# A fused graph-attention, linear-attention and int8 layer on one core: column maxima from a transposed copy, scales through DRAM, softmax sums on ScalarE

## The chip, the core and the metric

One core of a Trainium2 chip runs the whole kernel in one launch. The metric is the device time of an execution in microseconds; the profile's span runs from the first to the last instruction and is a little shorter. TensorE (PE) multiplies matrices, VectorE (DVE) and ScalarE (ACT) do elementwise work, GpSimd (POOL) issues some of the transfers, SyncE (SP) the rest.

## The reference, cut to what matters

96 nodes with 1024 features. A layer norm feeds two branches whose sums are added to x; a third branch with int8-like quantisation is added at the end.

```python
xn = _layernorm(x)
# graph attention: 16 heads of 64, mask from 3072 edges
q = xn @ wq.T + bq;  k = xn @ wk.T + bk;  v = xn @ wv.T + bv
q2, k2, v2 = q @ wiq.T + biq, k @ wik.T + bik, v @ wiv.T + biv
scores = einsum('hnd,hmd->hnm', q2, k2) * scale + mask[None]
gnn = einsum('hnm,hmd->hnd', softmax(scores), v2) @ wo.T + bo
# linear attention and a small feed-forward (mix)
mq, mk, mv = layer_norm(xn, g1, be1) @ qkv_w + qkv_b
y  = linear_attention(elu(mq)+1, elu(mk)+1, mv) @ out_w + out_b
y1 = xn + y
mix = y1 + gelu(layer_norm(y1, g2, be2) @ w1 + b1) @ w2 + b2
x1 = x + gnn + mix
# quantised product: rhs is 1024 x 1024, one scale per column
rhs_scale = max(abs(rhs), axis=0) / 127
q_rhs = clip(round(rhs / rhs_scale), -127, 127)
out = x1 + (q_lhs @ q_rhs) * lhs_scale * rhs_scale
```

## The kernel before

The weights stream from HBM in 45 chunks of 1 MB through a ring of five buffers. SP issues chunk c + 5 as soon as TensorE has signalled chunk c done (`chunk_done`, L239). Products follow one another in a fixed order: q, mk, mq, mv, k, q2, ow, k2, v, v2, w12, wo. Two kinds exist. `project_T` (q, mq, k, q2, k2, v; L838) multiplies plain fp32, 16 matmuls of 96 columns per 128 output features. `project_rows` (mk, mv, ow, v2, wo; L869) splits each weight unit of 128 rows into a high and a low half in fp32r: ScalarE copies the high half (`high_weights`, L329), VectorE subtracts it from the weight (`low_weights`, L491), and TensorE runs three products per unit (L862 to L864). Units are numbered 0 to 39, eight for each of mk, mv, ow, v2, wo; six of them fit into `w_hi` and `w_lo`.

Each engine has one hand-written instruction order and semaphores between engines, so that every instruction waits for all that stand before it on its own engine.

On VectorE the order is: first layer norm, edge keys, one-hot matrices of the edges' nodes (`src_hot` L557, `dst_val` L558), then low halves of mk mixed with the search for duplicate edges (L570, three rounds), the multiply of `dst_val` with the edge codes (L587), low halves of mv, the mask, and `max_rhs(0)`. Then follow the linear attention's numerators, `max_rhs(1)`, `scale_rhs(0)`, `y_low` (L681, for which it waits until TensorE has transposed `y_rows`), low_weights(16, 24) for ow, `scale_rhs(1)`, `y1_rows` (L689), layer norm 2, `max_rhs(2)`, the affine transform of layer norm 2 (`ln2T`), `max_rhs(3)`, `scale_rhs(2)`, and the softmax of four groups of four heads: `shift_scores` (scale and mask L703, max L707, subtract L709) and `normalise` (sum L717, reciprocal L719, multiply L721). Then low_weights(24, 26), low_values(1), low_weights(26, 28), copies of the turned probabilities (L742) between low_weights(28, 32), `scale_rhs(3)`, low_weights(32, 34) and the copy `v2_rows_b` (L747).

rhs is handled in four chunks of 256 columns by two buffers `rhs_stage`. `max_rhs` (L637) reduces each chunk over its eight row blocks, POOL reduces over the partitions (L289, L300), and `scale_rhs` (L642) makes scale and reciprocal for 256 columns in all 128 partitions, multiplies (L652) and clips (L655). ScalarE's `round_rhs` (L342) rounds with two passes into `rhs_q`, after which POOL loads the next chunk into that buffer (L293). The quantised product stands at the very end (L1077).

ScalarE's part of the softmax is one exp per group (L414). TensorE multiplies the scores between the first and the second chunk of v (L993), starts v2 with units 24 to 27, turns the probabilities (L1004), goes on with units 28 to 31, then w1, the product of probabilities and values (L1032), w2 and wo. Before ow it transposes `y_rows` (L855), then runs the last chunk of q2. In the middle of k2 it transposes the rows of layer norm 2.

Of the kernel before, what the change touches and what calls it, by code (L numbers as in the profile page):

```python
# [84 lines left out]
def build(nc, x, weights, rhs, cols, row_vectors, edge_cols, edge_rows, etw, out):  # L85
    assert CHUNKS % RING == 0
    with ExitStack() as ctx:
# [81 lines left out]
        mvb_rows = rscale[0:N, :]  # L169
# [82 lines left out]
        def _(pool):  # L252
# [57 lines left out]
        def _(act):  # L310
# [39 lines left out]
            deviation(0)  # L350
            act.wait_ge(ev("xn_tr"), 1)
# [42 lines left out]
            round_rhs(0)  # L394
# [25 lines left out]
            high_weights(24, 28)  # L420
# [12 lines left out]
            round_rhs(2)  # L433
# [12 lines left out]
            round_rhs(3)  # L446
# [8 lines left out]
        def _(dve):  # L455
# [66 lines left out]
            layer_norm(0, x_rows[:, :], xn_rows[:, :], "x_loaded", (16, 16))  # L522
# [35 lines left out]
            V.tensor_tensor(dst_val, iota_c, spread(edst, N), ALU.is_equal).then_inc(ev("dst_hot"), 1)  # L558
# [27 lines left out]
            dve.wait_ge(ev("dst_hot"), 1)  # L586
# [549 lines left out]
```

## Time and profile before

| | |
|---|---|
| device time, median of three runs | 203.83 us (201.19 to 205.7) |
| device time of the profiled execution | 201.06 us |
| its span | 199.3 us |
| busy: PE, weight loads, DVE, ACT, POOL | 178.8, 162.0, 157.1, 92.9, 17.9 us |
| mean granted TensorE clock | 0.973 of full speed |
| moved by DMA | 54.83 MB, mean 275 GB/s |

Busy times overlap, so they don't add up to the span. What an engine's work is worth depends on whether another engine waits for it; that is told by the waits and by the order in time.

### The profile page before, as it was taken

The page shows a single profiled execution, that of the slowest core. Times are in us where ns is not written, and L with a number is a line of the kernel's source. Part 1 is how long each engine was busy: PE and PEld are TensorE (multiplying, and loading weights), DVE is VectorE, ACT ScalarE, POOL GpSimd, SP SyncE. Part 2 cuts the span into 40 slices and gives each one's busy share as a digit, 9 for nine tenths or more (in the row PEclk, how much of TensorE's full clock was granted, in tenths as well). Part 3 has the DMA queues.
Part 4 walks back from the last instruction along what each step waited for, and adds up shares of the span by engine and source line. Part 5 has one row for each costly group of instructions (what it writes and reads, how often), then busy time and mean ns, then how long its engine had stood idle before and what let it go on. Part 6 is the DMA issues. An engine that isn't in the chain of part 4 may idle for free.

```text
span 199.3 us, 3418 instructions
## 1 busy us (share of the span) xinstructions
PE 178.8 (90%) x1341; PEld 162.0 (81%) x1342; DVE 157.1 (79%) x259; ACT 92.9 (47%) x141; POOL 17.9 (9%) x29
## 2 busy tenths in 40 slices
PE   7699999999897999999999979999649890999993
PEld 7598976989685999999988969999647680799663
DVE  2789998459999659940699949999983999697874
ACT  2296656046831021272890470404490898569100
POOL 4007100000140030110000022200000000000002
PEclk9999999999999999999999999999988998599999
DMA  5999999998889999889879989996743874000002
GB/s 152 418 429 418 266 330 418 336 416 344 307 266 403 421 326 418 353 334 349 340 279 381 390 316 291 349 363 214 256 194 94 330 243 178 0 0 3 0 0 79
DMA packets 8705, 54.83 MB, mean 275 GB/s; under 512 B 1362, under 2 KB 1746, under 8 KB 2418
## 3 DMA queue, kind: packets, MB, share of 16 engines
q1 hardware_dynamic: 7296, 48.02, 62.8%
q0 software_dynamic: 1024, 5.77, 9.9%
q10 hardware_dynamic: 372, 0.85, 1.6%
q8 instruction: 10, 0.16, 0.3%
q14 instruction: 3, 0.02, 0.0%
HBM read 53.85 MB, written 0.39 MB: 272 GB/s over the span
## 4 chain that ended last, share of the span: by engine, by line
PE 42%; DVE 39%; ACT 10%; issue 6%; DMA 2%; ACTq 0%; DVEq 0%
PE bank L846 18%; DVE w_lo L496 10%; PE bank L862 5%; PE bank L864 5%; PE bank L863 4%; ACT w_hi L340 4%; DVE ramax L639 4%; DVE junk L570 3%; PE bank L1067 3%; DVE rhs_stage L652 2%; ACT rhs_stage L346 2%; DVE rinv L650 2%; PE bank L1039 2%; DMA x_rows<-x_in 2%; DVE rhs_stage L558 1%
## 5 line engine op out<-in xcount | busy, mean ns | idle before, releaser
L496 DVE TENSOR_TENSOR w_lo<-ring,w_hi 128x1024 fp32r<-128x1024 f32 (+2 forms) x41 | 46.9, 1192 | 1.8 <-ACT w_hi L340 1.6
L340 ACT ACTIVATE w_hi<-ring 128x1024 fp32r<-128x1024 f32 (+2 forms) x41 | 40.2, 1032 | 11.3 <-DMA ring<-weights 8.8
L846 PE MATMUL bank<-xnT,ring 128*128 128x96 f32 x384 | 44.2, 275 | 0.3 <-ACT xnT L352 0.3
L846 PEld LDWEIGHTS bank<-xnT,ring 128*128 128x128 f32 x384 | 43.5, 192 | 1.0 <-ACT xnT L352 0.4
L862 PE MATMUL bank<-w_hi,y_parts 128*128 128x512 f32 x48 | 19.4, 404 | 2.7 <-DVE w_lo L496 2.7
L862 PE MATMUL bank<-w_hi,v_parts 128*128 128x256 f32 (+1 forms) x48 | 16.5, 343 | 5.1 <-DVE w_lo L496 5.1
L864 PE MATMUL bank<-w_hi,y_parts 128*128 128x512 f32 x48 | 18.7, 390 | 0.0
L863 PE MATMUL bank<-w_lo,y_parts 128*128 128x512 f32 x48 | 18.7, 390 | 0.0
L864 PE MATMUL bank<-w_hi,v_parts 128*128 128x256 f32 (+1 forms) x48 | 15.9, 332 | 0.0
L863 PE MATMUL bank<-w_lo,v_parts 128*128 128x256 f32 (+1 forms) x48 | 15.8, 330 | 0.0
L846 PEld LDWEIGHTS bank<-lnT,ring 128*128 128x128 f32 x128 | 14.5, 192 | 0.5 <-issue 0.4
L862 PEld LDWEIGHTS bank<-w_hi,v_parts 128*128 128x128 f32 x48 | 9.5, 199 | 6.5 <-issue 5.4
L846 PE MATMUL bank<-qT,ring 128*128 128x96 f32 x128 | 14.8, 275 | 0.0
L639 DVE TENSOR_REDUCE ramax<-rhs_stage 128x256 f32<-128x2048 f32 x4 | 14.7, 3687 | 0.0
L846 PE MATMUL bank<-lnT,ring 128*128 128x96 f32 x128 | 14.7, 275 | 0.0
L846 PE MATMUL bank<-kT,ring 128*128 128x96 f32 x128 | 14.6, 275 | 0.0
L846 PEld LDWEIGHTS bank<-kT,ring 128*128 128x128 f32 x128 | 14.5, 192 | 0.1
L846 PEld LDWEIGHTS bank<-qT,ring 128*128 128x128 f32 x128 | 14.5, 192 | 0.0
L862 PEld LDWEIGHTS bank<-w_hi,y_parts 128*128 128x128 f32 x48 | 9.0, 188 | 5.7 <-DVE w_lo L496 3.0
L346 ACT ACTIVATE rhs_stage<-rhs_stage 128x2048 f32<-128x2048 f32 x4 | 7.6, 1908 | 8.8 <-DVE rhs_stage L655 8.8
L570 DVE SCALAR_TENSOR_TENSOR junk<-bank,keyc,upper 128x128 f32<-128x128 f32 x24 | 8.4, 350 | 3.3 <-PE bank L884 2.3
L864 PEld LDWEIGHTS bank<-w_hi,y_parts 128*128 128x128 f32 x48 | 9.0, 188 | 2.0
(186 smaller groups left out, 252.3 us busy)
## 6 DMA issues: line engine op xcount, KB each, us to landing
ring<-weights SPq DMA_DIRECT2D x45, 1024.0 KB, 6.3
rhs_stage<-rhs POOLq DMA_DIRECT2D x4, 1024.0 KB, 7.8
x_rows<-row_vectors POOLq DMA_DIRECT2D x2, 384.0 KB, 14.5
x_rows<-x_in SPq DMA_DIRECT2D x1, 384.0 KB, 3.3
xn_rows<-row_vectors POOLq DMA_DIRECT2D x1, 384.0 KB, 8.4
rhs_stage<-row_vectors ACTq DMA_DIRECT2D x1, 384.0 KB, 8.7
rscale<-row_vectors ACTq DMA_DIRECT2D x1, 384.0 KB, 5.5
x_rows<-ln_rows POOLq DMA_DIRECT2D x1, 384.0 KB, 10.4
```

The lines of the kernel that those rows point to most:

```text
L340: A.activation(w_hi[:, u % PART_BUFS, cs], unit(u)[:, cs], ACT.Copy).then_inc(ev("w_high"), 1)
L346: A.activation(st, st, ACT.Copy, bias=ROUND).then_inc(ev("rhs_magic"), 1)
L496: V.tensor_tensor(w_lo[:, u % PART_BUFS, cs], unit(u)[:, cs], w_hi[:, u % PART_BUFS, cs], ALU.subtract).then_inc(ev("w_low"), 1)
L570: V.scalar_tensor_tensor(junk[:, :], bank[b][:, (c % TPB) * P:(c % TPB + 1) * P], keyc[:, c:c + 1], upper[:, :], ALU.is_equal, ALU.mult, a ...
L639: V.tensor_reduce(ramax[:, c % 2, :], rhs_stage[:, c % 2, :].rearrange("p (k n) -> p n k", k=KT), AX.X, ALU.max, apply_absolute_value=True ...
L650: V.reciprocal(rinv[:, c % 2, :], sc).then_inc(ev("rhs_inv"), 1)
L652: V.tensor_tensor(st, st, rinv[:, c % 2, :].unsqueeze(1).to_broadcast([P, KT, 256]), ALU.mult)\
L846: ins = T.matmul(tiles(banks[j // TPB])[:, j % TPB, :], slot(w, q)[:, ((j % 2) * KT + k) * P:((j % 2) * KT + k + 1) * P], src[:, k, :], st ...
L862: T.matmul(out, parts[:, k, 0, :], w_high, start=first, stop=False, skip_group_check=True)
L863: T.matmul(out, parts[:, k, 0, :], w_low, start=False, stop=False, skip_group_check=True)
L864: return T.matmul(out, parts[:, k, 1, :], w_high, start=False, stop=last, skip_group_check=True)
L1067: T.matmul(bank[5][:, :], rhs_q[:, 0, 0:P], rhs_q[:, 0, 0:HALF], start=True, stop=True)
```

## The change

- A second copy of rhs, `rhs_cols`, is passed in transposed, so that partition p holds the columns 8p to 8p + 7 (two of them in each of four chunks). `max_rhs` reduces contiguous rows of it and gives 8 maxima per partition; no reduction over partitions is left. rhs is thus loaded twice, 4 MB each time. `scale_columns` makes 8 scales and 8 reciprocals per partition, POOL stores them in DRAM and loads them back broadcast to all partitions (`rinv`, 128 rows) and to 96 (`rscale`). max_rhs(2) and (3) and scale_columns stand between `y_low` and low_weights(16, 24).
- `scale_rhs` is only the multiply. Clipping comes after the rounding, on bf16 (`clip_rhs`). The four scale and round steps move: scale_rhs(0) and (1) behind low_weights(16, 24), (2) behind layer norm 2, (3) behind `ln2T`.
- Softmax: VectorE negates the maximum; ScalarE applies it as the bias of the exp, head by head, and sums with its accumulator. The subtract and the sum on VectorE go. High and low halves of units 24 to 27 are put between the groups.
- `dst_val` is written by 24 two-step tensor_scalars after the duplicates are known, in place of L558 and L587.
- Head: x is loaded in two halves, the first weight chunk too, and cols and etw are loaded from ScalarE's queue.

```diff
-            sp.dma_start(x_rows[:, :], x).then_inc(ev("x_loaded"), 16)
-            sp.dma_start(cols_sb[:, :], cols).then_inc(ev("cols_loaded"), 16)
-            sp.dma_start(etw_sb[:, :], etw).then_inc(ev("etw_loaded"), 16)
+            for h in range(2):
+                cs = slice(h * HALF, (h + 1) * HALF)
+                sp.dma_start(x_rows[:, cs], x[:, cs]).then_inc(ev(f"x_loaded{h}"), 16)
+            sp.dma_start(ring[:, 0, 0:D], weights[0][:, 0:D]).then_inc(ev("first_half"), 16)
+            sp.dma_start(ring[:, 0, D:CHUNK], weights[0][:, D:CHUNK]).then_inc(ev("slot_full0"), 16)
...
# POOL
+            for c in range(2, 4):
+                pool.wait_ge(ev("rhs_amax"), c - 1)
+                pool.dma_start(rhs_stage[:, c % 2, :], rhs_cols[c]).then_inc(ev(f"rhs_full{c % 2}"), 16)
             for c in range(2):
-                pool.wait_ge(ev("rhs_pmax"), c + 1)
-                pool.partition_all_reduce(ramax[:, c % 2, :], ramax[:, c % 2, :], P,
-                                          bass.bass_isa.ReduceOp.max).then_inc(ev("rhs_amax"), 1)
...
+                pool.wait_ge(ev("rhs_amax"), c + 3)
+                pool.dma_start(rhs_stage[:, c, :], rhs[c]).then_inc(ev(f"rhs_full{c}"), 16)
+
+            pool.wait_ge(ev("rhs_scale"), 2)
+            pool.dma_start(rhs_scales.rearrange("t (p j) -> p t j", p=P), rsc8[:, :, :]).then_inc(ev("scales_stored"), 16)
+            pool.wait_ge(ev("scales_stored"), 16)
+            pool.dma_start(rinv[:, :], rhs_scales[1:2, :].to_broadcast([P, D])).then_inc(ev("rinv_rows"), 16)
+            pool.dma_start(rscale[:, :], rhs_scales[0:1, :].to_broadcast([N, D])).then_inc(ev("rscale_rows"), 16)
+
+            pool.wait_ge(ev("rhs_rounded"), 1)
+            pool.dma_start(rhs_stage[:, 0, :], rhs[2]).then_inc(ev("rhs_full0"), 16)
             pool.wait_ge(ev("y1_rows"), 2)
             pool.wait_ge(ev("base"), 32)
             pool.dma_start(base_rows[:, :], y1_rows[:, :], accum_op=ALU.add).then_inc(ev("base"), 16)
...
+            pool.wait_ge(ev("rhs_rounded"), 2)
+            pool.dma_start(rhs_stage[:, 1, :], rhs[3]).then_inc(ev("rhs_full1"), 16)
# ScalarE
             deviation(0)
+            act.dma_start(cols_sb[:, :], cols).then_inc(ev("cols_loaded"), 16)
+            act.dma_start(etw_sb[:, :], etw).then_inc(ev("etw_loaded"), 16)
...
             for g in range(4):
-                act.wait_ge(ev("scores_shifted"), g + 1)
-                hs = group_heads(g)
-                pg = probs[:, hs[0]:hs[-1] + 1:2, :]
-                A.activation(pg, pg, ACT.Exp).then_inc(ev("probs_exp"), 1)
+                act.wait_ge(ev("scores_max"), g + 1)
+                for i, h in enumerate(group_heads(g)):
+                    c = 4 * g + i
+                    ins = A.activation(probs[:, h, :], probs[:, h, :], ACT.Exp, bias=nmax[:, c:c + 1],
+                                       accum_out=ssum[:, c:c + 1])
+                ins.then_inc(ev("probs_exp"), 1)
...
+                    high_weights(24, 25)
+                if g == 2:
+                    high_weights(25, 26)
+            high_weights(26, 28)
# VectorE
-            V.tensor_tensor(dst_val, iota_c, spread(edst, N), ALU.is_equal).then_inc(ev("dst_hot"), 1)
...
-            V.tensor_tensor(dst_val, dst_val, spread(code[:, :], N), ALU.mult).then_inc(ev("dst_val"), 1)
+            for c in range(EC):
+                ins = V.tensor_scalar(dst_val[:, c, :], node_iota[:, :], edst[:, c:c + 1], code[:, c:c + 1],
+                                      ALU.is_equal, ALU.mult)
+            ins.then_inc(ev("dst_val"), 1)
...
+                V.tensor_reduce(ramax[:, js], rhs_stage[:, c % 2, :].rearrange("p (j k) -> p j k", j=2),
+                                AX.X, ALU.max, apply_absolute_value=True).then_inc(ev("rhs_amax"), 1)
...
+            def scale_columns():
+
+                dve.wait_ge(ev("rhs_amax"), 4)
+                V.tensor_scalar(rsc8[:, 0, :], ramax[:, :], ABSMAX_FLOOR, 1.0 / INT8_MAX, ALU.max, ALU.mult)\
+                    .then_inc(ev("rhs_scale"), 1)
+                dve.wait_ge(ev("rhs_scale"), 1)
+                V.reciprocal(rsc8[:, 1, :], rsc8[:, 0, :]).then_inc(ev("rhs_scale"), 1)
...
+                dve.wait_ge(ev(f"rhs_full{c % 2}"), 16 * (c // 2 + 3))
+                dve.wait_ge(ev("rinv_rows"), 16)
+                V.tensor_tensor(st, st, rinv[:, c * QUARTER:(c + 1) * QUARTER].unsqueeze(1).to_broadcast([P, KT, QUARTER]),
+                                ALU.mult).then_inc(ev("rhs_scaled"), 1)
...
+                dve.wait_ge(ev("rhs_rounded"), c + 1)
+                V.tensor_scalar(rhs_q[:, c, :], rhs_q[:, c, :], INT8_MAX, -INT8_MAX, ALU.min, ALU.max)\
+                    .then_inc(ev("rhs_clipped"), 1)
...
+            max_rhs(2)
+            max_rhs(3)
+            scale_columns()
             low_weights(16, 24)
+            scale_rhs(0)
             scale_rhs(1)
...
+            clip_rhs(0)
+            scale_rhs(2)
             affine_T((2, 3), ln2T, "g2", "be2", "ln2_tr", "ln2T")
-            max_rhs(3)
-            scale_rhs(2)
+            clip_rhs(1)
+            scale_rhs(3)
```

## Rows read from the trace of the kernel before

**Rows 1.** The page's first part: busy time, share of the span, instructions.

```profile
PE 178.8 (90%) x1341; PEld 162.0 (81%) x1342; DVE 157.1 (79%) x259; ACT 92.9 (47%) x141; POOL 17.9 (9%) x29
```

**Rows 2.** Busy time by stage: stretch, length, engines, then clock, DMA share, GB/s.

```profile
66.50:99.00 32.50, 32.50 (x296) 32.50 (x295) 20.69 (x23) 11.48 (x23) 3.48 (x3) 1.00 0.95 365
142.70:147.00 4.30, 0.04 (x1) 0.02 (x1) 4.16 (x10) 4.23 (x6) 0.00 (x0) 1.00 0.83 305
147.00:154.30 7.30, 7.29 (x26) 5.81 (x27) 3.83 (x4) 2.46 (x7) 0.00 (x0) 0.77 0.21 59
```

**Rows 3.** Who TensorE waited for: us in total, times, longest.

```profile
PE bank L862 <- DVE w_lo L496: 7.8, 5, 4.3
```

**Rows 4.** VectorE in order of time, head and edge mask: start, duration, instruction.

```profile
4.17 1.28 DVE L459 BATCH_NORM_STATS2 stats<-x_rows 96x6 f32<-96x512 f32 x2 [2.70 <-DMA x_rows<-x_in]
...
17.15 4.17 DVE L558 TENSOR_TENSOR rhs_stage<-node_iota,edge_f 128x2304 bf16<-128x2304 f32 x1
...
47.58 2.56 DVE L587 TENSOR_TENSOR rhs_stage<-rhs_stage,code 128x2304 bf16<-128x2304 bf16 x1
...
58.24 0.20 DVE L597 TENSOR_SCALAR kT<-ident 96x96 f32<-96x96 f32 x1
58.35 0.20 DVE L598 TENSOR_SCALAR kT<-ident 96x96 f32<-96x96 f32 x1
```

**Rows 5.** In order of time around ow and k2: VectorE, then TensorE.

```profile
95.89 1.02 DVE L681 TENSOR_TENSOR y_parts<-bank,y_parts 128x384 fp32r<-128x384 f32 x2 [6.15 <-ACT y_parts L399]
97.22 9.34 DVE L496 TENSOR_TENSOR w_lo<-ring,w_hi 128x1024 fp32r<-128x1024 f32 x8 [0.30 <-ACT w_hi L340]
...
99.02 0.49 PE L862 MATMUL bank<-w_hi,y_parts 128*128 128x512 f32 x1
...
110.04 7.28 PE L846 MATMUL bank<-kT,ring 128*128 128x96 f32 x64
118.72 0.88 PE L855 MATMUL bank<-ident,xn_rows 96*128 96x96 f32 x8 [1.40 <-DVE xn_rows L477]
...
126.58 3.74 PE L846 MATMUL bank<-xnT,ring 128*128 128x96 f32 x32
```

**Rows 6.** Groups of instructions by form: busy us, mean ns, idle time before them.

```profile
L639 DVE TENSOR_REDUCE ramax<-rhs_stage 128x256 f32<-128x2048 f32 x4 | 14.7, 3687 | 0.0
...
L652 DVE TENSOR_TENSOR rhs_stage<-rhs_stage,rinv 128x2048 f32<-128x2048 f32 x4 | 9.2, 2292 | 0.1
...
L346 ACT ACTIVATE rhs_stage<-rhs_stage 128x2048 f32<-128x2048 f32 x4 | 7.6, 1908 | 8.8 <-DVE rhs_stage L655 8.8
...
L325 ACT ACTIVATE mqT<-bank,cols_sb 128x96 f32<-128x96 f32 x16 | 4.1, 343 | 3.6 <-PE bank L846 3.6
...
L707 DVE TENSOR_REDUCE smax<-kvz 96x4 f32<-96x384 f32 x4 | 2.2, 549 | 0.1
...
L414 ACT ACTIVATE kvz<-kvz 96x384 f32<-96x384 f32 x4 | 2.1, 523 | 10.6 <-DVE kvz L709 10.6
...
L618 DVE TENSOR_SCALAR kT<-kT,wmask 96x96 f32<-96x96 f32 x4 | 1.1, 266 | 0.1
```

**Rows 7.** POOL's transfers, issued at 57.0, then between 85 and 120: us to landing.

```profile
rhs_stage<-rhs POOLq DMA_DIRECT2D x1, 1024.0 KB, 9.5
...
rhs_stage<-rhs POOLq DMA_DIRECT2D x2, 1024.0 KB, 5.6
x_rows<-ln_rows POOLq DMA_DIRECT2D x1, 384.0 KB, 10.4
```

**Rows 8.** In order of time: softmax's start, w_hi 32 and 33, v2_rows_b.

```profile
133.58 0.55 DVE L703 SCALAR_TENSOR_TENSOR kvz<-bank,mask 96x384 f32<-96x384 f32 x1
...
163.89 1.99 ACT L340 ACTIVATE w_hi<-ring 128x1024 fp32r<-128x1024 f32 x2
...
168.20 0.68 DVE L747 COPY late<-bank 96x512 f32<-96x512 f32 x1
```

**Rows 9.** TensorE in order of time, a matmul of v2 after the idle stretch.

```profile
149.20 0.63 PE L862 MATMUL bank<-w_hi,v_parts 128*128 128x512 f32 x1
```

More of the change, by code:

```diff
@@ L82, with build @@
 NCOLS = COL_B1 + 1
-def build(nc, x, weights, rhs, cols, row_vectors, edge_cols, edge_rows, etw, out):
+def build(nc, x, weights, rhs, rhs_cols, cols, row_vectors, edge_cols, edge_rows, etw, out):
     assert CHUNKS % RING == 0
@@ L152, in build @@
         lscale = sb("lscale", [N, 4])
-        ramax = sb("ramax", [P, 2, 256])
-        rinv = sb("rinv", [P, 2, 256])
-        rscale = sb("rscale", [P, D])
+        ramax = sb("ramax", [P, KT])
+        rsc8 = sb("rsc8", [P, 2, KT])
+        rinv = sb("rinv", [P, D])
+        rscale = sb("rscale", [N, D])
+        rhs_scales = nc.dram_tensor("rhs_scales", (2, D), F32, kind="Internal").ap()
         q8T = sb("q8T", [P, KT, N], BF16)
@@ L168, in build @@
         y1_rows = kf_rows
-        mvb_rows = rscale[0:N, :]
+        mvb_rows = rscale[:, :]
         ediag, far, esum, ecodef, absent, mtmp, ecode_bits = (kT[0:N, i, :] for i in range(7))
@@ L646, in scale_rhs @@
-                sc = rscale[:, c * 256:(c + 1) * 256]
-                V.tensor_scalar(sc, ramax[:, c % 2, :], ABSMAX_FLOOR, 1.0 / INT8_MAX, ALU.max, ALU.mult)\
-                    .then_inc(ev("rhs_scale"), 1)
-                dve.wait_ge(ev("rhs_scale"), c + 1)
-                V.reciprocal(rinv[:, c % 2, :], sc).then_inc(ev("rhs_inv"), 1)
-                dve.wait_ge(ev("rhs_inv"), c + 1)
-                V.tensor_tensor(st, st, rinv[:, c % 2, :].unsqueeze(1).to_broadcast([P, KT, 256]), ALU.mult)\
-                    .then_inc(ev("rhs_div"), 1)
@@ L664, in _ @@
             max_rhs(1)
-            scale_rhs(0)
             for b, (j0, j1) in enumerate(PAIRS):
@@ L708, in shift_scores @@
                 dve.wait_ge(ev("smax"), g + 1)
-                V.tensor_tensor(pg, pg, spread(mx, N), ALU.subtract).then_inc(ev("scores_shifted"), 1)
+                V.tensor_scalar(nmax[:, 4 * g:4 * g + 4], mx, -1.0, None, ALU.mult).then_inc(ev("scores_max"), 1)
             def normalise(g):
@@ L730, in _ @@
             shift_scores(0)
-            for g in range(1, 4):
-                shift_scores(g)
-                normalise(g - 1)
+            shift_scores(1)
+            normalise(0)
+            shift_scores(2)
+            normalise(1)
+            low_weights(24, 25)
+            shift_scores(3)
             low_values(0)
+            normalise(2)
+            low_weights(25, 26)
             normalise(3)
-            low_weights(24, 26)
+            low_weights(26, 27)
             low_values(1)
-            low_weights(26, 28)
+            low_weights(27, 28)
             for g in (0, 2):
@@ L743, in _ @@
                 low_weights(28 + g, 30 + g)
-            scale_rhs(3)
+            clip_rhs(2)
+            clip_rhs(3)
             low_weights(32, 34)
@@ L816, in _ @@
             dve.wait_ge(ev("ls"), 1)
-            V.tensor_scalar(xl_rows[:, :], rscale[0:N, :], ls, None, ALU.mult).then_inc(ev("scales"), 1)
+            V.tensor_scalar(xl_rows[:, :], rscale[:, :], ls, None, ALU.mult).then_inc(ev("scales"), 1)
             dve.wait_ge(ev("scales"), 1)
```

54 lines of the change are left out of this document (23 added, 31 removed).

## The prediction

> **What bounds the kernel now.** I read the page's busy shares first, then a table by stage, then who TensorE waited for, then VectorE's order of work around each wait. TensorE is busy 90% of the span and its weight loads 81% [rows 1], so only its idle time and its slow stretches can be won. From 66.5 to 99.0 us it has no gap [rows 2]: work taken from VectorE there is worth nothing. It waited 7.8 us in five places for low halves of weights (w_lo, from VectorE), 4.3 of it in one [rows 3]. That one is 142.7 to 147.0, where VectorE works through the softmax, 4.16 us busy of 4.30; in the 7.3 us behind it the granted clock is 0.77 [rows 2], so 23% of them, 1.7 us, are lost. The softmax costs about 6 us on the path. Two other places are VectorE's too: the edge mask ahead of the mv product, and layer norm 2, for which TensorE waits 1.4 us at 118.7 [rows 5].
>
> The profiled execution took 201.06 us, its span 199.3: 1.7 us lie around the span. The median of the three runs is 203.83, 1.4% above it. I work out a difference on the span and add it to both. About 2% is what a measurement of this kernel can tell from no change.
>
> **Head in halves.** Two statistics, 1.28 us together, start when all of x has landed [rows 4]. With x in two loads the first runs while the second half lands: -0.65 us. The cols and etw loads now cost ScalarE two issues in an idle stretch; if cols lands a microsecond late, lnT moves, whose low parts TensorE needs only at 24: nothing.
>
> **Edge mask.** L558 (4.17 us) goes [rows 4]. VectorE gets earlier to the first mk units, but these wait for weights too; I count -0.15, so the last keys come at -0.8. The 2.56 us multiply L587 [rows 4] becomes 24 tensor_scalars of 96 columns. One with a pointer takes 0.27 us [rows 6], and independent ones without start 0.11 apart [rows 4]. Bounds: 24 x 0.11 = 2.6 and 24 x 0.27 = 6.4. I take 0.18 (they don't wait for one another, but read two pointers): 4.4, so +1.9. It is on the path, since low_weights(8, 14), queued behind it, already keeps TensorE waiting. Sum at 66.5: +1.1 us, carried by the gapless stretch to 99.0.
>
> **The maxima, now ahead of the ow weights.** The old reduce reads 2048 elements with a stride of 256 and takes 3.69 us; a contiguous one of 384 takes 0.549, and a multiply over 2048 takes 2.29 [rows 6]. I take 2.3, near the multiply of the same length; upper bound 3.69, if the layout changes nothing, lower 2.0. Two of the four lie in slack. The other two stand between y_low and low_weights(16, 24), with scale_columns behind them (two tiny operations, 0.45). y_low ends at 96.9, the first low half starts at 97.2, TensorE starts ow at 99.0 [rows 5]. The insert is 2 x 2.3 + 0.45 = 5.05; slack of 0.6 and a wait of 0.3 absorb 0.9: TensorE stands idle 4.1 us where it never did. After the idle 4.3 us its matmuls took 0.63 [rows 9], and units 24 to 27 took 7.3 us [rows 2] where four of ow's eight units take 11.0 / 2 = 5.5 [rows 5]; I charge the same 1.7 us again. Start of ow 99.0 + 1.1 + 4.1 = 104.2, end 104.2 + 11.0 + 1.7 = 116.9, that is +6.9 against 110.0 [rows 5].
>
> **Scales through DRAM.** Gone are POOL's partition reductions (in slack) and VectorE's 256-column scales and reciprocals. Added: y_low ends at 98.0, the maxima at 102.6, the scales at 103.1. POOL has issued rhs[0] (100.3) and rhs[1] (102.6); behind them in its queue stand the store of the scales, a wait for it, then rinv (512 KB) and rscale (384 KB). A 1 MB load landed 5.6 us after its issue (two of them), but 9.5 us at 57.0 [rows 7]. Store complete at 102.6 + 5.6 + 1 = 109.2, or 113.1; the broadcast, half as large, 5 to 5.5. So rinv arrives at R = 114.2 to 118.6; I take 115, since 5.6 was seen wherever VectorE was quiet. Queued behind it on VectorE: scale_rhs(0) and (1), 2.3 each, y1_rows, layer norm 2; TensorE's second half of k2 waits for the norm. Two adds, statistics, deviation and scaling take 4.1: R + 8.7 = 123.7. TensorE ends k2's first half at 116.9 + 7.1 = 124.0, so the old wait of 1.4 us is gone. The rest of k2 took 126.6 - 118.7 = 7.9 [rows 5]: 131.9.
>
> *A rule on it.* The load with 9.5 us was issued at 57.0, and VectorE went on to fp32 tensor_scalars from 58.24 [rows 4, 7]. The Trainium skill, "SBUF — State Buffer", section "Who interferes with whom", says that VectorE in a two-port mode (tensor_scalar, copies) blocks GpSimd, which then can't write descriptors, while a tensor_tensor takes only the read side. The 9.5 us agree with its first half. By it the train of low_weights tensor_tensors over the rinv issue is harmless and R is 114 to 115; were every train to block, R would be near 118.
>
> **Chunks 2 and 3 of rhs.** round(0), two passes of 1.91 [rows 6], ends at R + 2.3 + 3.8 = R + 6.1 and releases rhs[2], landed R + 12.1. scale_rhs(2), which now stands before affine_T, ends R + 14.4, affine_T R + 16.6 = 131.6: covered by k2, v starts at 131.9. round(1) ends R + 11.5 and releases rhs[3], behind the y1 accumulation in POOL's queue (10.4 us [rows 7], R + 6.7 to R + 17.1): landed R + 20. scale_rhs(3) ends R + 22.3 = 137.3, where shift_scores(0) starts; before, 133.6 [rows 8].
>
> **Softmax.** VectorE loses a subtract and a sum per group, each about the 0.549 of the max, for a tiny negate. ScalarE's four exps of 0.523 [rows 6] become sixteen with an accumulator. A 96-column activation takes 0.34 [rows 6] and overlaps its neighbour; the accumulator's read isn't in the trace. Bounds 0.26 and 0.6 each; I take 0.45, 1.8 a group. w_hi 24 and 25 (1.0 each [rows 8]) now stand between groups. From 137.3: exp 0 and 1 end 140.4 and 142.2; first vT and its high half 143.8; w_hi 24 144.8; exp 2 146.6; w_hi 25 147.6; exp 3 149.4; w_hi 26 and 27 151.5; second vT 153.0; on VectorE low_values(1) and low 27 154.7. TensorE took 142.7 - 126.6 = 16.1 for v with the scores: 148.0, starts v2 at once, and is through unit 27 (1.4) at 156.1. Before, that was at 154.3: +1.8. The idle 4.3 and the slow clock's 1.7 us are gone here, but paid at 99.
>
> **After it.** scale_rhs(3) becomes two clips on bf16, so VectorE is free early; then ScalarE gates, whose w_hi 32 and 33 still come at 163.9 to 165.9, and v2_rows_b, at 168.2 before [rows 8], starts about 167.2: -0.95. The wo product and the tail keep their order: 0. DMA gains 4 MB of rhs_cols and 0.9 of broadcasts; the load share is 0.95 between 66.5 and 99.0 [rows 2], yet TensorE never waits for weights there, five chunks being in flight: 0.
>
> Sum: +1.8 - 0.95 = +0.9 us. 201.06 becomes 201.9, the median 204.7.
>
> **Rivals.** *Forecast*, 0.40: 204.7, with its own range 202.5 to 206.5.
> *Slower*, 0.28: R comes late, a serial chain of transfers. From 115 on affine_T and shift_scores follow it one for one. It decides at R = 118.2: +3.2 + 0.9 = +4.1, over 2%. For it: 9.5 us was seen, and a reduce of 3.69 would move R by 2.8. R = 119.5 gives +5.4: 209.2. Against it: 5.6.
> *Faster*, 0.20: the exps cost near 0.26 each. Then TensorE alone bounds v2: 148.0 + 4 x 1.37 = 153.5 for 156.1 (-2.6); with dst_val pieces at 0.11 another -1.8, and a clock that holds at 99 lets R's lower end count, -0.8: 204.7 - 5.2 = 199.5. It decides at -4.1 from 203.8, 199.7.
> *The change does nothing that counts*, 0.12: the new stall and the old one exchange exactly, 203.8.
> So faster 0.20, same 0.52, slower 0.28. The range reaches from the faster case to the slower: 199.5 to 209.5.
>
> **What would show it.** A wait of TensorE for w_lo of about 4 us between 99 and 105 and a clock below 1.0 behind it; reduces near 2.3; VectorE idle at about 112 to 115, released by rinv's DMA; no idle of TensorE over 2 us from 140 to 150; exps near 0.45. I am wrong if ow starts without a wait, if VectorE waits for rinv over 5 us, or if dst_val takes under 3 us.

## The result and the profile after

| | before | after |
|---|---|---|
| median | 203.57 us of 4 runs (201.19 to 205.7) | 213.44 us of 4 runs (211.85 to 215.27) |
| ratio of times | | 1.050, 95% interval 1.033 to 1.067 |
| profiled execution, its span | 201.06, 199.3 us | 215.27, 213.5 us |
| moved by DMA | 54.83 MB | 59.96 MB |

The change makes the kernel slower by about 5%. The 204.7 us of the prediction is 8.7 us short, and the result lies above its range. Medians and ranges, here and below, take all executions of a kernel, the ratios only those within about 1.5% of its fastest, before and after. The profiled execution after is 14.2 us longer than the one before by span, where the other three are 10.8 to 13.6 longer (spans 210.1 to 212.9); differences read from the trace are therefore a little large, those between whole kernels go by the ratios.

The page's first part, against [rows 1]:

```profile
PE 187.1 (88%) x1342; PEld 168.9 (79%) x1342; DVE 137.2 (64%) x271; ACT 96.9 (45%) x169; POOL 15.9 (7%) x32
```

VectorE has lost 20 us of work, and the kernel takes 14 us longer: its share was never the limit. TensorE's own work has grown by 8.3 us with one matmul more in the records. That is slow clock, seen in the windows of the kernel after (the columns of [rows 2]):

```profile
66.50:104.50 38.00, 38.00 (x320) 36.85 (x318) 16.19 (x26) 8.58 (x22) 1.08 (x2) 1.00 1.02 400
104.50:108.40 3.90, 0.16 (x2) 0.02 (x1) 3.83 (x6) 3.77 (x8) 1.78 (x3) 0.78 0.81 305
108.40:121.80 13.40, 13.39 (x48) 10.86 (x49) 7.81 (x7) 2.12 (x2) 1.07 (x2) 0.81 0.89 345
144.40:151.40 7.00, 6.99 (x34) 6.89 (x36) 2.86 (x2) 3.93 (x6) 0.00 (x0) 0.53 0.38 156
```

ow's 48 matmuls, six for each of its eight units (third line), took 13.4 us, 11.0 before [rows 5]; v's first chunk with the start of the scores (fourth) took 7.0 us at a clock of 0.53, about the lower of the two levels, where that chunk alone took 3.74 before [rows 5]. Both stand behind a wait. Who TensorE waited for, against [rows 3]:

```profile
PE bank L900 <- DVE w_lo L511: 10.1, 5, 4.3
PE bank L893 <- DVE xn_rows L492: 4.8, 2, 3.0
...
PE bank L884 <- DVE yT L503: 2.6, 1, 2.6
```

And the kernel after in order of time: first VectorE, then POOL's issues, then TensorE.

```profile
48.53 5.85 DVE L601 TENSOR_SCALAR rhs_stage<-node_iota,edge_f,code 128x96 bf16<-128x96 f32 x24
...
101.32 1.02 DVE L705 TENSOR_TENSOR y_parts<-bank,y_parts 128x384 fp32r<-128x384 f32 x2 [6.15 <-ACT y_parts L408]
102.26 4.47 DVE L657 TENSOR_REDUCE ramax<-rhs_stage 128x2 f32<-128x2048 f32 x2
...
123.25 4.49 DVE L673 TENSOR_TENSOR rhs_stage<-rhs_stage,rinv 128x2048 f32<-128x2048 f32 x2 [7.04 <-DMA rinv<-rhs_scales]
...
139.94 2.29 DVE L673 TENSOR_TENSOR rhs_stage<-rhs_stage,rinv 128x2048 f32<-128x2048 f32 x1 [7.27 <-DMA rhs_stage<-rhs]
...
107.54 0.74 POOL L298 DMA_DIRECT2D rhs_scales<-rsc  x1
116.36 0.56 POOL L300 DMA_DIRECT2D rinv<-rhs_scales  x1 [8.08 <-DMA rhs_scales<-rsc]
...
129.72 0.54 POOL L304 DMA_DIRECT2D rhs_stage<-rhs  x1 [12.28 <-ACT rhs_q L356]
...
56.87 0.76 PE L900 MATMUL bank<-w_hi,y_parts 128*128 128x512 f32 x1 [4.29 <-DVE w_lo L511]
57.43 0.63 PE L901 MATMUL bank<-w_lo,y_parts 128*128 128x512 f32 x1
...
108.41 0.77 PE L900 MATMUL bank<-w_hi,y_parts 128*128 128x512 f32 x1 [3.74 <-DVE w_lo L511]
...
132.13 0.88 PE L893 MATMUL bank<-ident,xn_rows 96*128 96x96 f32 x8 [3.04 <-DVE xn_rows L492]
132.84 8.94 PE L884 MATMUL bank<-kT,ring 128*128 128x96 f32 x64
144.41 5.86 PE L884 MATMUL bank<-xnT,ring 128*128 128x96 f32 x26 [2.63 <-DVE yT L503]
```

The way to 14 us, each time after less its time before: VectorE's y_low +5.4 us (101.32 for 95.89 [rows 5]), ow's first product +9.4, the transposes of layer norm 2 in k2 +13.4, v's start +17.8. So four stalls of TensorE add up, with the slow matmuls behind them: at mv (56.87), at ow (108.41), at the layer norm, behind which the second half of k2 took 8.94 us for 7.3 before, and at yT. The slow chunk of v makes it +21.1 at the scores. Until the probabilities are turned (169.95 for 154.15) 5.3 of that come back: 3.0 in the softmax itself, which takes 17.6 us from its first shift (152.33) to the turn where it took 20.6 from 133.58 [rows 8], and 2.3 because VectorE starts it 1.0 us after the scores begin, where it came 3.3 us after them behind scale_rhs(2). The rest of the kernel gives back 1.6.

### The profile page after: what moved, and what is told of

It reads as the page before. It is cut to its first block, busy times and chain, and to the rows that moved or that the text cites. A ratio compares the mean times of both kernels' runs of the same rounds, so it can differ in the third digit from the quotient of the medians.

```text
span 213.5 us, 3463 instructions
## 1 busy us (share of the span) xinstructions
PE 187.1 (88%) x1342; PEld 168.9 (79%) x1342; DVE 137.2 (64%) x271; ACT 96.9 (45%) x169; POOL 15.9 (7%) x32
## 2 busy tenths in 40 slices
DMA packets 9826, 59.96 MB, mean 281 GB/s; under 512 B 1506, under 2 KB 1906, under 8 KB 3154
## 4 chain that ended last, share of the span: by engine, by line
PE 48%; DMA 17%; DVE 14%; issue 10%; ACT 9%; POOL 1%; SPq 0%; ACTq 0%; DVEq 0%; POOLq 0%
PE bank L884 24%; DMA ring<-weights 6%; PE bank L900 5%; DMA rhs_stage<-rhs 5%; PE bank L902 5%; PE bank L901 5%; DMA rhs_scales<-rsc 4%; ACT w_hi L348 3%; DVE rhs_stage L601 3%; PE bank L1105 2%; DVE ramax L657 2%; ACT kvz L425 2%; DMA x_rows<-x_in 2%; DVE w_lo L511 2%; DVE junk L584 1%
## 5 line engine op out<-in xcount | busy, mean ns | idle before, releaser
L884 PE MATMUL bank<-xnT,ring 128*128 128x96 f32 x384 | 47.4, 287 | 2.9 <-DVE yT L503 2.6
L884 PEld LDWEIGHTS bank<-xnT,ring 128*128 128x128 f32 x384 | 46.6, 203 | 3.8 <-DVE yT L503 2.8
L900 PE MATMUL bank<-w_hi,y_parts 128*128 128x512 f32 x48 | 21.4, 447 | 8.7 <-DVE w_lo L511 8.7
L901 PE MATMUL bank<-w_lo,y_parts 128*128 128x512 f32 x48 | 20.6, 430 | 0.0
L902 PE MATMUL bank<-w_hi,y_parts 128*128 128x512 f32 x48 | 20.6, 429 | 0.0
L900 PEld LDWEIGHTS bank<-w_hi,y_parts 128*128 128x128 f32 x48 | 10.2, 212 | 12.2 <-issue 8.7
L673 DVE TENSOR_TENSOR rhs_stage<-rhs_stage,rinv 128x2048 f32<-128x2048 f32 x4 | 9.1, 2290 | 15.4 <-DMA rhs_stage<-rhs 8.4
L900 PE MATMUL bank<-w_hi,v_parts 128*128 128x256 f32 (+1 forms) x48 | 15.9, 331 | 1.4 <-DVE w_lo L511 1.4
L884 PE MATMUL bank<-kT,ring 128*128 128x96 f32 x128 | 16.2, 293 | 0.0
L884 PEld LDWEIGHTS bank<-kT,ring 128*128 128x128 f32 x128 | 16.2, 210 | 0.1
L902 PE MATMUL bank<-w_hi,v_parts 128*128 128x256 f32 (+1 forms) x48 | 15.3, 319 | 0.0
L884 PE MATMUL bank<-qT,ring 128*128 128x96 f32 x128 | 14.8, 275 | 0.0
L902 PEld LDWEIGHTS bank<-w_hi,y_parts 128*128 128x128 f32 x48 | 10.1, 211 | 2.4
L901 PEld LDWEIGHTS bank<-w_lo,y_parts 128*128 128x128 f32 x48 | 10.2, 212 | 2.0
## 6 DMA issues: line engine op xcount, KB each, us to landing
xn_rows<-row_vectors POOLq DMA_DIRECT2D x1, 384.0 KB, 12.7
```

What stands on the lines that cost most here:

```text
L673: V.tensor_tensor(st, st, rinv[:, c * QUARTER:(c + 1) * QUARTER].unsqueeze(1).to_broadcast([P, KT, QUARTER]), ALU.mult).then_inc(ev("rhs_s ...
L884: ins = T.matmul(tiles(banks[j // TPB])[:, j % TPB, :], slot(w, q)[:, ((j % 2) * KT + k) * P:((j % 2) * KT + k + 1) * P], src[:, k, :], st ...
L900: T.matmul(out, parts[:, k, 0, :], w_high, start=first, stop=False, skip_group_check=True)
L901: T.matmul(out, parts[:, k, 0, :], w_low, start=False, stop=False, skip_group_check=True)
L902: return T.matmul(out, parts[:, k, 1, :], w_high, start=False, stop=last, skip_group_check=True)
```

## The experiments

In each, only the edit named differs from the kernel it starts from. "The base" of the later ones is e3: the changed kernel with the old edge mask and with max_rhs(2), max_rhs(3) and scale_columns ahead of y_low. Four groups of runs were timed, each with its own runs of the kernel before: e1, e2, e3, e5; then e6, e7, e8, e10; then e9, e12, e13, e14; then e15, e16.

**e1, the old edge mask in the changed kernel.**

```diff
+ V.tensor_tensor(dst_val, iota_c, spread(edst, N), ALU.is_equal)        # behind src_hot
- for c in range(EC): V.tensor_scalar(dst_val[:, c, :], node_iota, edst[:, c:c+1], code[:, c:c+1], ...)
+ V.tensor_tensor(dst_val, dst_val, spread(code[:, :], N), ALU.mult)
```

> The changed kernel with the edge mask's matrix made the old way: one one-hot compare ahead and one 2.56 us multiply, in place of 24 tensor_scalars that took 5.85 us. Theory A (VectorE's order sets the time, and each delay passes down the chain): the 3.3 us come off the path and TensorE's wait ahead of mv shrinks from 4.3 to about 1, so its clock stays high there: another 1.5 us. In all -4 to -5 us, about 207.5 us. Theory B (the serial transfers of rhs behind y_low set the time whatever comes before): what is saved ahead is lost in the wait for transfers, -1 us or less.

Measured 208.18 us (205.88 to 209.82), ratio 1.023 (1.013 to 1.032), against 1.050 for the whole change. Who TensorE waited for in it:

```profile
PE bank L899 <- DVE w_lo L511: 8.5, 6, 3.7
...
PE bank L892 <- DVE xn_rows L492: 2.5, 2, 1.5
PE bank L883 <- DVE yT L503: 1.6, 1, 1.6
```

The 4.3 us wait at mv is gone, the 3.7 at ow stays. TensorE starts k at 67.49 instead of 71.74: the new mask costs 4.25 us of trace, of which 3.3 are VectorE's (5.85 for 2.56 us [rows 4]) and 1 is the clock behind the wait, where matmuls took 0.63 (57.43 above). With the old mask k still starts 1.2 us later than in the kernel before (66.31).

**e2, the maxima ahead of y_low in the changed kernel; e3, both.**

```diff
+ max_rhs(2); max_rhs(3); scale_columns()      # ahead of y_low
  y_low
- max_rhs(2); max_rhs(3); scale_columns()
  low_weights(16, 24)
```

> The changed kernel with max_rhs(2), max_rhs(3) and scale_columns ahead of y_low, in the 6.1 us in which VectorE waits for ScalarE, and low_weights(16, 24) straight behind y_low. Theory A: TensorE's 3.7 us wait ahead of ow goes, and the slow clock behind it (2.4 us); the scales are made 5 us earlier, so rinv arrives before the ow product ends. About -7 us, near 205. Theory B: only the 5 us by which rinv comes earlier count, -5 us, and TensorE's wait moves to layer norm 2.

> Both edits of the two kernels before it together. Theory A: the gains add, -11 to -12 us, about 201, a little faster than the kernel before. Theory B: the sum is smaller than the parts, since the transfers of rhs[2] and rhs[3] then bind: 205 or more.

Measured: e2 210.06 us, ratio 1.037 (1.032 to 1.042); e3 204.52 us, ratio 1.014 (1.006 to 1.023). Who TensorE waited for in e3:

```profile
PE bank L892 <- DVE xn_rows L492: 7.5, 2, 6.7
PE bank L899 <- DVE w_lo L511: 5.4, 6, 1.2
```

VectorE of e3 in order of time, then POOL's issues:

```profile
90.57 4.46 DVE L656 TENSOR_REDUCE ramax<-rhs_stage 128x2 f32<-128x2048 f32 x2
95.06 0.17 DVE L662 TENSOR_SCALAR rsc<-ramax 128x8 f32<-128x8 f32 x1
...
117.17 4.49 DVE L672 TENSOR_TENSOR rhs_stage<-rhs_stage,rinv 128x2048 f32<-128x2048 f32 x2 [6.94 <-DMA rinv<-rhs_scales]
...
95.84 0.74 POOL L298 DMA_DIRECT2D rhs_scales<-rsc  x1
108.13 0.55 POOL L300 DMA_DIRECT2D rinv<-rhs_scales  x1 [11.54 <-DMA rhs_scales<-rsc]
```

The stall at ow has gone, but the rest of the gain was not there to take: scales that are ready at 95.5 let the first scale_rhs start at 117.17, 21.7 us later, where the changed kernel took 16.1 (107.2 to 123.25). TensorE now waits 6.7 us at the layer norm, which stands behind scale_rhs(0) and (1) on VectorE, and the second half of k2 takes 10.0 us behind that wait. In e2 the same stretch took 22.9 us (99.3 to 122.15), and TensorE waited 6.8 us at the layer norm: the wait moved there, as its second theory had it, and less was gained than either theory said; 1.037 against 1.050 of the changed kernel is no difference that the two intervals would show. In e3 ScalarE's last two high halves for ow waited 3.0 us for a chunk of weights, which cost TensorE 0.8 us.

**e5, the changed kernel without the way through DRAM.** `rinv` is loaded early from another input of the same kind of shape, so it holds no reciprocals; store and `rscale` stay.

```diff
- pool.dma_start(rinv, rhs_scales[1:2, :].to_broadcast([P, D]))      # behind the store
+ pool.dma_start(rinv, row_vectors[4][0:1, :].to_broadcast([P, D]))  # ahead of rhs_cols[0]
```

> The changed kernel, where rinv is filled early from another input (its values are not the reciprocals, so the quantised product is wrong in value); the store of the scales and the broadcast of rscale stay. This takes the round trip through DRAM off scale_rhs(0). Theory A: VectorE's 7.0 us wait for rinv goes; rhs[0] and rhs[1] have landed by then, rounding and the load of rhs[2] start 6 us earlier, so TensorE's waits of 3.0 (layer norm 2) and 2.6 us (ln2T) and the slow clock behind them shrink: -6 to -8 us. Rival: rhs[2]'s transfer is slow because of the weight chunks beside it, not because it starts late; then only the first wait goes, -2 to -3 us.

Measured 207.72 us, ratio 1.026 (1.019 to 1.032), against 1.050. The wait for the layer norm is 0.9 us in all, that for yT is gone. The late rinv is worth 2.4%, about 5 us, by ratios from two groups of runs whose intervals all but touch (1.019 to 1.032, and 1.033 to 1.067).

**e6, the store and both broadcasts ahead of rhs[0] and rhs[1] in POOL's queue; e7, the three issued by ScalarE instead of POOL; e8, e7 with layer norm 2 ahead of scale_rhs(0).** All from the base.

```diff
 # e6, POOL
- rhs[0], rhs[1]; store; wait; rinv; rscale
+ store; wait; rinv; rscale; rhs[0], rhs[1]
 # e7, ScalarE
+ store                     # ahead of y_high
+ wait; rinv; rscale        # behind high_weights(16, 20)
 # e8, VectorE behind low_weights(16, 24); scale_rhs(2) and (3) go behind the softmax
- scale_rhs(0); scale_rhs(1); y1_rows; layer_norm(2); clip_rhs(0); scale_rhs(2); affine_T; ...
+ y1_rows; layer_norm(2); scale_rhs(0); affine_T; scale_rhs(1); clip_rhs(0); ...
```

> e3_both, and POOL issues the store of the scales, the wait for it and both broadcasts ahead of the loads of rhs[0] and rhs[1]. In e3 the store took 12.3 us to land and the broadcast 8.5. Theory A (the store is slow because it stands behind 2 MB on POOL's own queue): it lands in about 3 us, rinv arrives before 106, VectorE's 6.9 us wait for rinv goes, TensorE's 6.7 us wait for layer norm 2 shrinks to under 2; rhs[0] and rhs[1] land near 110, in time. 199 to 200 us. Rival B (the store and the broadcast are slow because of the weight chunks on the other queue, or because VectorE's train keeps POOL from writing descriptors): they stay over 8 us each, the time stays near 204.

> e3_both, and the store of the scales and both broadcasts are issued from ScalarE's queue instead of POOL's, so they stand behind nothing of POOL's and need no descriptors from POOL. Rhs[0] and rhs[1] stay where they were on POOL. Theory A: as e6_order, about 199 to 200 us; ScalarE may lose up to a microsecond waiting for the store. If POOL's descriptors were the cause and not the order, this is faster than e6_order by more than 2 us.

> e7_actq, and VectorE does y1_rows and layer norm 2 before any scale_rhs, affine_T before scale_rhs(1), and scale_rhs(2) and (3) after the softmax; ScalarE's roundings move accordingly. No wait for a transfer of rhs stands ahead of anything TensorE needs. Theory A: TensorE's waits at layer norm 2 and ln2T fall to about 1 us together: 196 to 198 us, faster than the kernel before by 2 to 3%. Rival: VectorE's and ScalarE's work, put later, delays v2's low halves by as much, and the time is that of e7.

Measured: e6 206.22 us, ratio 1.018 (0.982 to 1.053); e7 204.92 us, 1.016 (0.995 to 1.038); e8 207.52 us (203.78 to 208.87), without a ratio. None of them is a gain over e3 that these runs could tell. In order of time e6 shows

```profile
95.34 0.73 POOL L294 DMA_DIRECT2D rhs_scales<-rsc  x1 [16.12 <-DVE rsc L665]
100.55 0.55 POOL L296 DMA_DIRECT2D rinv<-rhs_scales  x1 [4.48 <-DMA rhs_scales<-rsc]
...
116.63 2.29 DVE L672 TENSOR_TENSOR rhs_stage<-rhs_stage,rinv 128x2048 f32<-128x2048 f32 x1 [9.58 <-DMA rhs_stage<-rhs]
```

and e7

```profile
95.58 0.39 ACTq L402 DMA_DIRECT2D rhs_scales<-rsc  x1
...
108.89 0.36 ACTq L408 DMA_DIRECT2D rinv<-rhs_scales  x1
...
117.10 4.50 DVE L672 TENSOR_TENSOR rhs_stage<-rhs_stage,rinv 128x2048 f32<-128x2048 f32 x2 [0.68 <-DMA rinv<-rhs_scales]
```

In e6 the small store is quick (5 us for 12), and now it is rhs[0], issued behind it, that comes late: first scale_rhs at 116.63. In e7 the scales have a queue of their own, and it starts at 117.10, when rinv lands; ow's low halves had held VectorE until 116.4 anyway. Three orders, one time for the first scale_rhs; in e6 the second had to wait for rhs[1] until 121.61. e7 also pays on ScalarE, whose high halves for ow stand behind its wait for the store: TensorE waited 7.3 us there in one piece. e8 keeps that wait (7.4 us), so it says nothing on the layer norm's order alone; what it was made for stays open.

**e13, three of the four rhs_cols loads left out of the base; e15, rhs[0] and rhs[1] left out of it.** All other work stays.

```diff
 # e13: all four maxima read the first copy
- rhs_cols[1], rhs_cols[2], rhs_cols[3]        # rhs[0] and rhs[1] both behind the fourth maximum
 # e15: scale_rhs(0) and (1) work on what the stage holds
- rhs[0], rhs[1]
```

> The edge mask as before, maxima ahead of y_low, and three of the four rhs_cols loads left out (all four maxima read the first one, so the values are wrong; 3 MB less traffic, the rest of the work unchanged). Theory A (contention: the 4 MB of extra loads put the weight ring behind, so that DMA share stays at 1.0 from 66 to 125 us and every transfer of the scale chain waits in it): store complete 6 us or less after its issue instead of 11.5, rinv about 6 us after that, VectorE's wait for rinv gone or under 2 us, TensorE's wait for layer norm 2 under 2 us: 200 us. Theory B (the chain is slow in itself, behind the two 1 MB loads issued just ahead of it): store 11 us, rinv 8, layer norm wait above 5: 204.5 us, as with the four loads.

> The edge mask as before, maxima ahead of y_low, and the loads of rhs[0] and rhs[1] left out (scale_rhs(0) and (1) work on what the stage holds, so the values are wrong; 2 MB less between the maxima and rinv, the rest of the work unchanged). Theory A (the 21 us from the scales to the first scale_rhs are the time that the DMA engines need for rhs[0], rhs[1], the broadcasts and the weights of that stretch): without the 2 MB the store completes within 6 us instead of 12, rinv 7 us after that, R 13 to 14 us after the scales instead of 21, no wait of TensorE for layer norm 2 over 2 us, 198.5 to 201 us. Theory B (a small store and a broadcast are slow in themselves while the weights stream): store 10 us or more, R 19 or more, 204.5 us.

Measured: e13 206.13 us, ratio 1.017 (1.009 to 1.026), no gain: its store waits 10.6 us and its first scale_rhs stands at 119.34, 21.8 us behind the scales (97.6). e15 202.09 us, ratio 0.999 (0.995 to 1.003), 1.5% below the base, whose interval (1.006 to 1.023) it doesn't meet, though above the 198.5 to 201 us that were expected. POOL and VectorE of e15 in order of time:

```profile
95.82 0.74 POOL L295 DMA_DIRECT2D rhs_scales<-rsc  x1 [16.12 <-DVE rsc L662]
101.84 0.56 POOL L297 DMA_DIRECT2D rinv<-rhs_scales  x1 [5.28 <-DMA rhs_scales<-rsc]
...
108.93 4.49 DVE L669 TENSOR_TENSOR rhs_stage<-rhs_stage,rinv 128x2048 f32<-128x2048 f32 x2 [1.41 <-DMA rinv<-rhs_scales]
```

Scales at 95.5, first scale_rhs at 108.93: 13.4 us for 21.7. So it is the 2 MB that stretch the chain, in whatever order or queue they go; the 3 MB of copies, landed before it, don't. The DMA part of the profile for 95 to 115 us shows the engines behind it; first the kernel before:

```profile
DMA  8959899841537999949899979999979899898988
...
DMA packets 949, 6.87 MB, mean 343 GB/s; under 512 B 112, under 2 KB 112, under 8 KB 112
```

then the base e3:

```profile
DMA  9999999999999999999999999999999899999999
...
DMA packets 1223, 8.33 MB, mean 417 GB/s; under 512 B 131, under 2 KB 147, under 8 KB 269
...
q1 hardware_dynamic: 779, 5.71, 69.0%
q0 software_dynamic: 443, 2.61, 31.8%
```

Each digit is half a microsecond. Before, POOL's queue moves nothing in these 20 us, and with the weights alone the engines have gaps; in e3 there is none. POOL's queue (q0) moved 2.61 MB in these 20 us, 131 GB/s, beside the weights' 286. The 2 MB and rinv's 512 KB are 2.6 MB, at that rate 20 us by estimate; from the issue of rhs[0] (93.13) to rinv's landing (117.17) it took 24. In e15, without the 2 MB, the share of the engines was 0.85 between the scales and the first scale_rhs. In the changed kernel the stretch was 16 us, and the likely reason is that TensorE stood still at ow and asked for no weights: from 107 to 123 the weights' queue moved 2.92 MB, 183 GB/s for 286, and POOL's 2.77 MB. No run tests this last point. e15 has a new stall of its own, as TensorE's waits show:

```profile
PE bank L880 <- DVE yT L500: 5.1, 1, 5.1
```

rhs[2], issued at 115.41, is in use only at 126.71, and affine_T, which makes yT, stands behind it on VectorE.

**e12, the base with the head as before.**

```diff
- x in halves; first weight chunk in halves; cols, etw on ScalarE's queue
+ x, cols, etw, first weight chunk whole, on SP's queue
```

> The edge mask as before, maxima ahead of y_low, and the head as before too (x in one load, cols and etw on SyncE's queue ahead of the weights, the first weight chunk whole): what is left of the change is the rhs chain and the softmax. Theory A (the head's halves cost: cols and etw land late, lnT and softplus wait, the first low half starts 0.6 us late): k starts near 66.3 instead of 67.5 and the time is 203.4, 1 us less. Theory B (my prediction: the halves gain 0.65): 205.1.

Measured 207.0 us, ratio 1.023 (1.014 to 1.031), against 1.014 of the base in another group of runs. That speaks for the halves, but the intervals overlap, and its profiled execution took 5.44 us for TensorE's first chunk of q where e3's took 3.81, and the rest of its trace runs 1.2 us behind e3's from there on.

**e9, the softmax edit alone in the kernel before; e10 and e14, with the high and low halves of units 24 to 27 between the groups too (one kernel, timed twice); e16, that with the head in halves.**

```diff
- V.tensor_tensor(pg, pg, spread(mx, N), ALU.subtract);  A.activation(pg, pg, ACT.Exp)
- V.tensor_reduce(sm, pg, AX.X, ALU.add)
+ V.tensor_scalar(nmax[...], mx, -1.0, None, ALU.mult)
+ for each head: A.activation(probs[:, h, :], probs[:, h, :], ACT.Exp, bias=nmax[...], accum_out=ssum[...])
```

> The kernel before with the softmax edit alone (negated maxima as bias, sums by the accumulator, sixteen exps); the high and low halves of 24 to 27 stay where they were. Theory A (it is the removed passes of VectorE that count): TensorE's 4.3 us wait for w_lo shrinks to about 2, time 200.5 to 201.5. Theory B (only the halves put between the groups count, the removed passes being replaced one for one by the wait for ScalarE's sixteen exps): 203 to 204, no change.

> The kernel before with the softmax edit alone (shift and sums on ScalarE) and the halves of units 24 to 27 between its groups. In the changed kernel ScalarE's pair of exp and accumulator read came every 0.36 us and the stretch from the first shift to the turn of probabilities took 17.6 us, in the kernel before 20.6. Theory A: the same here, -3 us, and the slow clock behind the idle stretch goes or shrinks: -3 to -4, near 199. Rival: ScalarE's longer chain (w_hi and vT between the exps) takes the place of VectorE's: -1 us or less.

> The kernel before with the softmax edit and the halves of 24 to 27 between the groups, the same kernel as before in more rounds. Theory A (the softmax part is worth about 5 us alone, as the stretch behind the scores shows in the changed kernel): 198.5 us, ratio 0.975 to 0.98. Theory B (what it wins at the softmax comes back as a slower clock or a later wait): 201 to 202, ratio 0.99.

> The kernel before with the softmax edit, the halves of 24 to 27 between the groups, and the head in halves: the change without the rhs chain and without the new edge mask. Theory A (in the profiled executions with x in one load TensorE's first chunk took 3.8 to 7.1 us, with x in halves it took 3.81 in nearly all, because TensorE idles less between its warm matmuls and the first transposes): 1 to 2 us better than the same kernel without it, 197.5 us, ratio 0.97. Theory B (the late cols and low halves cost what the early statistics gain): 199 to 200, ratio 0.975 to 0.98, as without the halves.

| | median, us | ratio, 95% interval |
|---|---|---|
| e9, softmax | 201.17 (198.2 to 204.42) | 0.985 (0.979 to 0.991) |
| e10, with the halves of 24 to 27 | 197.68 (196.97 to 204.97) | 0.977 (0.954 to 1.000) |
| e14, the same | 200.68 (197.4 to 201.8) | 0.976 (0.966 to 0.986) |
| e16, with the head in halves | 200.85 (198.01 to 201.77) | 0.987 (0.980 to 0.994) |

In e9 TensorE still waits 2.4 us at the start of v2, and its first products there run at the lower clock. In e14, in order of time, it does not:

```profile
135.36 10.96 PE L855 MATMUL bank<-xnT,ring 128*128 128x96 f32 x96
146.92 0.50 PE L871 MATMUL bank<-w_hi,v_parts 128*128 128x512 f32 x1 [0.60 <-DVE v_parts L731]
147.26 0.40 PE L872 MATMUL bank<-w_lo,v_parts 128*128 128x512 f32 x1
...
153.12 0.49 PE L871 MATMUL bank<-w_hi,v_parts 128*128 128x512 f32 x1 [0.91 <-DVE w_lo L502]
```

The wait is 0.60 for 4.27 before, and matmuls take 0.40 for 0.63 [rows 9]. This kernel beats both, the one before by 2.4% (1.4 to 3.4). The medians, set against those of the kernel before in the same groups, give 1.1% for e9, 3.2% and 1.4% for e10 and e14, and 0.8% for e16, and from the first shift to the turn of the probabilities e14's trace is 3.1 us shorter than before, 1.5%: the gain lies between 1.4 and 2.4%, and that the halves between the groups add to e9's is not shown, the intervals overlap. e16 shows no gain from the head on top of it.

## Why the prediction was wrong

- **"R comes late, a serial chain of transfers", given 0.28 as a rival, is what happened, and more.** The step that failed: "A 1 MB load landed 5.6 us after its issue (two of them) ... Store complete at 102.6 + 5.6 + 1". The prediction added up the latencies of transfers that had nothing ahead of them in POOL's queue. From the issue of rhs[1] the store was through after 9.3 us (107.02 to 116.36) for 6.6 predicted, the broadcast took 6.9 for 5 to 5.5; rhs[2] landed after 10.2 (129.72 to 139.94) for 6. From y_low's end to scale_rhs(0) it was 20.9 us for 17, within the rival's own 20.2 to 21.5 (R of 118.2 to 119.5 with y_low's end at 98.0). e5 puts it at 5 us of time; e6, e7, e13 and e15 put the cause on the 2 MB in that stretch, not on the queue's order, nor on the copies. "DMA gains 4 MB ... 0" was right for the copies as such, and for a weak reason: that TensorE never waits for weights doesn't tell whether another transfer finds room. The kernel before had the price in its trace. These two were issued at 57.58 and 58.1, behind the load of 9.5 us [rows 7]:

```profile
rhs_stage<-rhs POOLq DMA_DIRECT2D x1, 1024.0 KB, 14.2
x_rows<-row_vectors POOLq DMA_DIRECT2D x1, 384.0 KB, 17.5
```

The prediction put the 9.5 down to a busy VectorE and took 5.6 "wherever VectorE was quiet". That reading was wrong: under the second of those two loads, 116.3 to 121.9, VectorE was busy for 4.2 of 5.6 us. What they share is that nothing stood ahead of them in the queue.
- **Where the 13.9 us between forecast and trace arose** (places in the trace less those of the prediction): 4.3 up to y_low's end, 2.4 of them the mask and 2.0 that k starts 1.2 us late even with the old mask (e1), where -0.8 was forecast; 3.9 in R, so that the second half of k2 starts at 132.13 for 124.0; 4.4 by rhs[2], yT and the slow half of k2 (v at 144.41 for 131.9); 1.3 by v's slow chunk less what the softmax gained over its forecast (the turn at 169.95 for 156.1).
- **Edge mask, +1.9 predicted, 4.25 measured.** A piece took 0.244 us (5.85 / 24), for 0.18 taken and bounds of 0.11 and 0.27: +1.5. The other step that failed is that a wait of this length also slows what follows; the prediction charged that at ow and not here.
- **The maxima ahead of the ow weights: right.** 2.24 us each (2.3 predicted), idle 3.74 (4.1), ow 13.4 us long (12.7). Yet e3 against e1 puts the placement alone at only 0.9% in time (1.014 for 1.023, with intervals that overlap), because the transfers behind it set the layer norm.
- **"So the old wait of 1.4 us is gone": wrong.** It became 3.0, with a slow half of k2 behind it, 2.6 more for yT and a slow chunk of v behind that. In e5, without the late rinv, the wait for yT is gone and that for the layer norm is 0.9, so they follow from R.
- **Softmax: right in kind, low in size.** Exps and their sums came every 0.36 us (bounds 0.26 and 0.6, 0.45 taken), as the groups by form of the kernel after show:

```profile
L425 ACT ACTIVATE kvz<-kvz,nmax 96x96 f32<-96x96 f32 x16 | 5.8, 360 | 5.5 <-DVE nmax L738 5.5
L425 ACT ACTIVATION_READ_ACCUMULATOR kvz<-kvz,nmax 96x1 f32 x16 | 3.0, 186 | 0.0
```

The reads lie under the next exp. From the first shift to the turn the prediction has 18.8 us (137.3 to 156.1), the trace 17.6, and the kernel before had 20.6. The edit alone, with the halves, gives 1.4 to 2.4% (e14).
- **Head in halves, -0.65: not borne out.** q started at 8.41 for 8.32, since the second half of x landed late (the two statistics start 1.6 us apart), and "if cols lands a microsecond late ... nothing" didn't hold: lnT waited 1.46 us for cols in the changed kernel, and in e1 it waited 1.17 us and the first low half came 0.5 us later. e12 speaks for a gain of 0.9%, e16 against e14 for a loss of 1.1%. Its sign stays open.
- **After it, v2_rows_b -0.95: right**, it went from +15.8 at the turned probabilities to +14.8 (183.04 for 168.20 [rows 8]).
- **The rule on GpSimd's descriptors** isn't what decided. Counted from y_low's end its two values of R are 17 and 20 us, and 20.9 was measured, near the one for a GpSimd that is blocked. But in e7, where GpSimd has no part in store and broadcasts, these took 13.3 and 8.1 us for 12.0 and 9.0 in e3, and the first scale_rhs starts at 117.10 against 117.17.

In ratios, each kernel holding one part more: softmax with the halves 0.976 (e14); with the rhs chain and the head 1.014 (e3); with the maxima behind y_low 1.023 (e1); with the new mask 1.050. So the chain of transfers, with the head, costs 3.8%, the placement 0.9%, the mask 2.7%, and the softmax gives 2.4%. These are differences of neighbouring ratios from several groups of runs, each uncertain by about a percent, the mask's by nearly two. Of the 3.8%, e15 shows 1.5% to be the 2 MB; that the rest is rhs[2], for which yT now waits 5.1 us, is read from its trace and not tested.

## What to carry to other kernels

Before adding up transfers, look what stands ahead of each in its queue and sum the bytes of all queues in that stretch: with the weights streaming at 286 GB/s, 2.6 MB more took 24 us, and a store of 8 KB took 12. A latency read from a transfer that stood alone is not the price of one behind others (5.6 and 14.2 us for the same 1 MB). Charge a new wait of TensorE with the slow matmuls behind it, wherever it falls; in the changed kernel each of the four waits of 2.6 to 4.3 us had them. A combined edit can hide a good part: test each part in the kernel before, where here the softmax alone was worth keeping.

## What the runs showed that was not expected

- Small transfers are not quick when the engines are full: 8 KB needed 12 us from issue to landing in e3 and 13.3 on a queue of its own in e7, 5.7 in e15 without the 2 MB beside it, and 4.9 in e6, where they were issued behind it.
- The length of a wait alone doesn't tell whether slow matmuls follow. Before the transposes of layer norm 2 TensorE waited 1.40 us in the kernel before [rows 5] and 1.48 us in e1; the second half of k2 then took 7.31 us in the first and 10.09 us in the second.
- TensorE's first chunk of q, the same 32 matmuls, took 3.81 us in most profiled executions, 5.44 in e2 and e12, 6.5 in e16 and 7.0 in e9, e10 and e14. The clock was granted lower there (0.69 in e12, 0.52 in e14, 1.00 in e3), and e16 has the same head as e3. A difference of up to 3 us between two executions can lie in the first 16 us; no run here shows what decides it.
- The one-hot `dst_val` of 128 x 2304 took 4.17 us in the kernel before [rows 4], in e9, e10, e12, e14 and e16, and 2.55 in e1, e3, e6, e7, e8, e13 and e15; the cause wasn't looked for.
